# An eight-layer hybrid model on one core: weight loads inside the norms, lead counts by three engines, and 8 KB rows for the parts of q and k

### What is the reference?

```python
x = x + attn_a(_layernorm(x))      # 1: 16 heads of 8, scores plus -log1p(softplus(decay)*log1p(dist))
x = x + ffn0(_layernorm(x))        # 2: 7 experts, top 2, capacity; one shared expert
x = x + attn_b(_layernorm(x))      # 3: recurrent, 16 heads of 8
x = x + ffn0(_layernorm(x))        # 4
x = x + mqa(_layernorm(x))         # 5: 16 query heads of 64, one key head
x = x + ffn1(_layernorm(x))        # 6: 8 experts of 176, top 2, plus a gated shared one
x = x + retention(_layernorm(x))   # 7: 8 heads
x = x + ffn1(_layernorm(x))        # 8
```

```python
q, k, v = jnp.split(x @ w_attn, 3, axis=-1)
scores = jnp.einsum('bhqd,bhkd->bhqk', q, k) * (1.0 / jnp.sqrt(jnp.float32(D)))
att = jax.nn.softmax(scores + attn_mask[None], axis=-1)
y = jnp.einsum('bhqk,bhkd->bhqd', att, v)
```

### What does the change do?

The loads of each layer's weights move from a block of their own into the block of the norm; waits for what a layer needs go to the norm's end or to the first user (`here`). The norm's ScalarE part copies each batch between the roots. The lead counts of the semaphores are added by TensorE, ScalarE and VectorE, a third each, and X is loaded by batches, each with its own semaphore. In layer 1 the columns of the q and k weights are permuted on the host, the parts lie in DRAM as rows of 8 pairs by 512 tokens (8 KB), and are read by 12 loads a batch instead of 24, at other places of the order; the rows of ones in `ks` come by four loads, V is filled in the opening, and the softplus steps move behind the copies and cuts. The result is stored by batches inside the last layer. The other layers (`recurrent`, `attention_mqa`, `ffn1`) are changed as `ffn0` below.

```diff
+                    if came is not None:
+                        dve.wait_ge(came[b].sem, came[b].at(16))
...
+        if load is not None:
+            block.sync(load)
         @block.gpsimd
         def _(pool):
+            if pad is not None:
+                pad(pool)
...
-            for b in range(B):
+            def root(b):
                 act.wait_ge(var_ready.sem, var_ready.at(b + 1))
                 nc.scalar.activation(sd[:, b, :], ve[:, b, :], ACT.Sqrt).then_inc(std_ready.sem, 1)
-            for b in range(B):
+            def copy(b):
                 act.wait_ge(turned.sem, turned.at(b + 1))
+                if here is not None and b == 0:
+                    act.wait_ge(*here)
                 dst = xnT[:, b * T:(b + 1) * T]
                 if gain is None:
                     nc.scalar.activation(dst, tp[:, b, :], ACT.Copy).then_inc(entered.sem, 1)
                 else:
                     nc.scalar.activation(dst, tp[:, b, :], ACT.Identity, bias=shift, scale=gain).then_inc(entered.sem, 1)
+            root(0)
+            for b in range(1, B):
+                root(b)
+                copy(b - 1)
+            copy(B - 1)
         @block.tensor
         def _(pe):
             def score(b):
                 pe.wait_ge(entered.sem, entered.at(b + 1))
+                if here is not None and b == 0:
+                    pe.wait_ge(*here)
...
+        if store is not None:
+            @block.sync
+            def _(sp):
+                for c in range(B):
+                    sp.wait_ge(added.sem, added.at(c + 1))
+                    store(sp, c)
...
+        first = (("wqk", "re_wqk"), ("bqk", "re_bqk"), ("wv", "re_wv"), ("wg", "re_wg"), ("xq_cos", "xq_cos"), ("xq_sin", "xq_sin"),
+                 ("xk_cos", "xk_cos"), ("xk_sin", "xk_sin"))
+        then = (("wp", "re_wp"), ("bp", "re_bp"), ("decays", "decays"), ("parity", "parity"), ("kdec", "kdec"), ("qdec", "qdec"),
+                ("same_head", "same_head"), ("chunk_decay", "chunk_decay"), ("centre", "centre"))
+        def load(sp):
+            for n, key in first:
+                sp.dma_start(W[n][:, :] if len(W[n].shape) == 2 else W[n][:, :, :], D[key]).then_inc(big.sem, 16)
+            for i, key in enumerate(("re_bv", "re_bg")):
+                sp.dma_start(W["bvg"][:, i, :], D[key].broadcast_to([P, 256])).then_inc(big.sem, 16)
+            for n, key in then:
+                sp.dma_start(W[n][:, :] if len(W[n].shape) == 2 else W[n][:, :, :], D[key]).then_inc(small.sem, 16)
+            sp.wait_ge(big.sem, big.at(16 * (len(first) + 2)))
...
-CUTS = ((0, 0), (0, 1), (1, 0), (0, 2), (2, 0), (1, 1))
+RUNS = ((0, 3), (3, 2), (5, 1))
+CUTS = tuple((i, n) for n, (_, many) in enumerate(RUNS) for i in range(many))
...
-PER_LOAD = 2 * 2 * len(CUTS) * 16
+PER_LOAD = 2 * 2 * len(RUNS) * 16
+PER_STORE = 2 * 2 * 16
...
-def load_parts(sp, S, b, qs, ks, parts_q, parts_k):
+def load_parts(sp, S, b, run, qs, ks, parts_q, parts_k):
     loaded = S["loaded0"], S["loaded1"]
-    for c, (pq, pk) in enumerate(CUTS):
-        for dst, dram, part in ((qs, parts_q, pq), (ks, parts_k, pk)):
-            for e in range(2):
-                row = 64 * e + c * A_HD
-                sp.dma_start(dst[row:row + A_HD, b % 2, :, :],
-                             dram[part, :, b, :].rearrange("(h e d) t -> e d h t", e=2, d=A_HD)[e]).then_inc(loaded[b % 2].sem, 16)
+    first, many = RUNS[run]
+    for e in range(2):
+        rows = slice(64 * e + first * A_HD, 64 * e + (first + many) * A_HD)
+        sp.dma_start(qs[rows, b % 2, :, :].rearrange("p h t -> p (h t)"),
+                     parts_q[b, e, 0:many, :, :].rearrange("c d n -> (c d) n")).then_inc(loaded[b % 2].sem, 16)
+        sp.dma_start(ks[rows, b % 2, :, :].rearrange("p h t -> p (h t)"),
+                     parts_k[b, e, run, :, :].unsqueeze(0).broadcast_to([many, A_HD, A_PAIRS * T])).then_inc(loaded[b % 2].sem, 16)
...
-            for b in range(B):
+            def send_parts(b):
                 sp.wait_ge(parts_cut.sem, parts_cut.at(b + 1))
-                for i, dram in enumerate((parts_q, parts_k)):
-                    sp.dma_start(dram[:, :, b, :].rearrange("c p t -> p c t"), cut2[:, b % 2, i, :, :]).then_inc(cut_stored[b % 2].sem, 16)
-                if b < 2:
-                    sp.wait_ge(padded.sem, padded.at(2))
-                    sp.wait_ge(cut_stored[b].sem, cut_stored[b].at(2 * 16))
-                    load_parts(sp, S, b, qs, ks, parts_q, parts_k)
+                for e in range(2):
+                    for i, dram in enumerate((parts_q, parts_k)):
+                        sp.dma_start(dram[b, e, :, :, :].rearrange("c d (h t) -> (d h) c t", t=T),
+                                     cut2[64 * e:64 * e + 64, b % 2, i, :, :]).then_inc(cut_stored[b % 2].sem, 16)
+            send_parts(0)
+            send_parts(1)
+            sp.wait_ge(cut_stored[0].sem, cut_stored[0].at(PER_STORE))
+            for run in range(len(RUNS)):
+                load_parts(sp, S, 0, run, qs, ks, parts_q, parts_k)
+            send_parts(2)
+            send_parts(3)
             for half in cut_stored:
-                sp.wait_ge(half.sem, half.at(2 * 16 * (B // 2)))
+                sp.wait_ge(half.sem, half.at(PER_STORE * (B // 2)))
             for g in range(GROUPS):
                 send_maxima(g)
-                for nb in range(2, B):
-                    if g == GPB * (nb - 1):
+                for nb in range(1, B):
+                    run = g - GPB * (nb - 1)
+                    if run == 0 and nb >= 2:
                         sp.wait_ge(crossed.sem, crossed.at(6 * A_PAIRS * (nb - 1)))
-                        load_parts(sp, S, nb, qs, ks, parts_q, parts_k)
+                    if 0 <= run < len(RUNS):
+                        load_parts(sp, S, nb, run, qs, ks, parts_q, parts_k)
...
-            act.wait_ge(expd0.sem, expd0.at(1))
-            nc.scalar.activation(dt[:, :], dt[:, :], ACT.Exp, scale=-1.0).then_inc(expd0.sem, 1)
-            act.wait_ge(expd0.sem, expd0.at(2))
-            nc.scalar.activation(dt[:, :], dt[:, :], ACT.Ln, bias=1.0).then_inc(expd0.sem, 1)
-            act.wait_ge(padded.sem, padded.at(3))
             for b in range(B):
                 act.wait_ge(qk_ready.sem, qk_ready.at(b + 1))
                 if b >= 2:
...
                 act.wait_ge(vg_ready.sem, vg_ready.at(b + 1))
                 nc.scalar.activation(V[:, b * TPB:(b + 1) * TPB, 0:A_HEADS, 0:A_HD],
                                      st[:, b % 2, :].rearrange("p (n h c) -> p n h c", h=A_HEADS, c=A_HD), ACT.Copy).then_inc(vg_copied.sem, 1)
+            act.wait_ge(expd0.sem, expd0.at(1))
+            nc.scalar.activation(dt[:, :], dt[:, :], ACT.Exp, scale=-1.0).then_inc(expd0.sem, 1)
+            act.wait_ge(expd0.sem, expd0.at(2))
+            nc.scalar.activation(dt[:, :], dt[:, :], ACT.Ln, bias=1.0).then_inc(expd0.sem, 1)
...
-            for slot in range(2):
-                nc.gpsimd.memset(ks[:, slot, :, :], 1.0).then_inc(padded.sem, 1)
-            nc.gpsimd.memset(V[:, :, :, :], 1.0).then_inc(padded.sem, 1)
...
-            dve.wait_ge(expd0.sem, expd0.at(3))
-            nc.vector.tensor_tensor(softplus[:, :], softplus[:, :], dt[:, :], ALU.add).then_inc(expd0.sem, 1)
             for b in range(B):
                 dve.wait_ge(qk_copied.sem, qk_copied.at(b + 1))
                 if b >= 2:
-                    dve.wait_ge(cut_stored[b % 2].sem, cut_stored[b % 2].at(2 * 16 * (b // 2)))
+                    dve.wait_ge(cut_stored[b % 2].sem, cut_stored[b % 2].at(PER_STORE * (b // 2)))
                 c = cut2[:, b % 2, :, :, :]
                 split3(own, nc, qk[:, b % 2, :, :], rest2[:, :, :], c[:, :, 0, :], c[:, :, 1, :], c[:, :, 2, :]).then_inc(parts_cut.sem, 1)
                 dve.wait_ge(parts_cut.sem, parts_cut.at(b + 1))
+            dve.wait_ge(expd0.sem, expd0.at(3))
+            nc.vector.tensor_tensor(softplus[:, :], softplus[:, :], dt[:, :], ALU.add).then_inc(expd0.sem, 1)
...
+            def pad(pool):
+                nc.gpsimd.memset(V[:, :, :, :], 1.0).then_inc(padded.sem, 1)
+                pool.wait_ge(padded.sem, padded.at(1))
+            def load(sp):
+                sp.dma_start(w[:, :], D["at_w"]).then_inc(big.sem, 16)
+                for slot in range(2):
+                    for e in range(2):
+                        sp.dma_start(ks[64 * e + KC:64 * e + KM, slot, :, :].rearrange("p h t -> p (h t)"), ones).then_inc(big.sem, 16)
+                sp.dma_start(drow[:, :], D["at_decay"].broadcast_to([P, A_HEADS])).then_inc(big.sem, 16)
+                sp.dma_start(log_dist[:, :], D["log_dist"]).then_inc(big.sem, 16)
+                sp.dma_start(keep[:, :], D["keep"]).then_inc(big.sem, 16)
+                sp.dma_start(wo[:, :, :], D["at_wo"].rearrange("p (a n) -> p a n", a=1)).then_inc(big.sem, 16)
+                load_constants(sp)
+                sp.wait_ge(big.sem, big.at(9 * 16))
```

(168 more changed lines are left out.)

59 lines of the change are left out of this document (20 added, 39 removed).

### What did one profiled run look like?

The page is one execution under the profiler, slowest core; times in us unless marked ns, Lnnn a source line. Parts: engine busy times, 40 slices in busy tenths (PEclk is TensorE's granted clock), DMA queues, the critical chain, the costliest instruction groups (busy, mean ns, idle before and its releaser), DMA issues. The chain is left out here.

```text
span 1722.7 us, 21882 instructions
## 1 busy us (share of the span) xinstructions
PE 1404.5 (82%) x7738; PEld 787.3 (46%) x7738; DVE 1021.0 (59%) x2006; ACT 637.5 (37%) x1366; POOL 404.5 (23%) x362
## 2 busy tenths in 40 slices
PE   2268888879949967994799999997899868968998
PEld 1113223357623325663466666676444345643443
DVE  3468778664346875434598989862344466533544
ACT  1624434542213343221376766750412103214121
POOL 3112223325520002462243433310300001113000
PEclk9569889979979996997899999997899978958999
DMA  1421120050123205013011111102000010020000
GB/s 48 87 60 20 21 39 2 2 220 18 36 91 110 87 24 220 14 39 110 21 30 28 29 26 32 26 14 65 0 1 0 24 47 1 1 64 1 1 0 24
DMA packets 46088, 72.40 MB, mean 42 GB/s; under 512 B 10857, under 2 KB 27850, under 8 KB 45218
## 3 DMA queue, kind: packets, MB, share of 16 engines
q1 hardware_dynamic: 43298, 65.86, 13.4%
q0 software_dynamic: 2688, 5.21, 1.1%
HBM read 48.47 MB, written 14.29 MB: 36 GB/s over the span
## 5 line engine op out<-in xcount | busy, mean ns | idle before, releaser
L2300 ACT ACTIVATE pt<-st 128x512 f32<-128x512 f32 (+1 forms) x192 | 90.2, 522 | 129.6 <-PE st L2211 82.7
L186 PE MATMUL tp<-ident,xn 128*128 128x128 f32 x128 | 35.5, 433 | 123.9 <-DVE xn L119 123.9
L1860 ACT ACTIVATE prob<-sc,nmax 128x512 f32<-128x512 f32 (+3 forms) x256 | 131.6, 526 | 12.3 <-DVE nmax L1909 12.3
L1921 DVE TENSOR_SCALAR prob<-prob,inv 128x512 f32<-128x512 f32 (+3 forms) x256 | 128.2, 553 | 3.4
L1909 DVE TENSOR_REDUCE nmax<-sc 128x2 f32<-128x1024 f32 (+3 forms) x128 | 102.3, 819 | 35.0 <-PE sc L1811 34.7
L440 DVE TENSOR_TENSOR su<-sg,pu 128x512 f32<-128x512 f32 x78 | 53.6, 687 | 115.5 <-ACT sg L379 115.5
L1870 ACT ACTIVATE probT<-tp 128x1024 f32<-128x1024 f32 (+1 forms) x96 | 84.7, 882 | 88.2 <-PE tp L1821 88.2
L315 PE MATMUL po<-hid,Wd 128*128 128x512 f32 x208 | 110.5, 613 | 7.6 <-DVE hid L444 7.6
L304 PE MATMUL pa<-xnT,Wg 128*128 (+1 forms) x208 | 111.7, 620 | 4.8 <-ACT su L367 4.1
L2364 POOL TENSOR_TENSOR pt<-pt,weight 128x256 f32<-128x256 f32 x64 | 67.2, 1051 | 191.7 <-ACT pt L2300 191.7
L305 PE MATMUL pu<-xnT,Wu 128*128 (+1 forms) x208 | 109.9, 611 | 0.0
(11 more groups left out here) (348 smaller groups left out, 2889.2 us busy)
## 6 DMA issues: line engine op xcount, KB each, us to landing
vb<-v_rows SPq DMA_DIRECT2D x32, 256.0 KB, 5.1
shifted<-plain SPq DMA_DIRECT2D x128, 64.0 KB
Wg<-in_ff_wg SPq DMA_DIRECT2D x2, 2048.0 KB
Wu<-in_ff_wu SPq DMA_DIRECT2D x2, 2048.0 KB
Wd<-in_ff_wd SPq DMA_DIRECT2D x2, 2048.0 KB
outbox<-zeros SPq DMA_DIRECT2D x8, 512.0 KB, 5.0
back<-outbox SPq DMA_DIRECT2D x8, 512.0 KB, 5.9
qs<-parts_q SPq DMA_DIRECT2D x48, 64.0 KB
```

Source lines behind the costliest of these rows:

```text
L1860: ins = nc.scalar.activation(prob[:, s % 3, e, at:at + w], sc[:, s % 2, e, at:at + w], ACT.Exp, bias=nmax[:, s % 3, e, i:i + 1], accum_out ...
L1921: ins = nc.vector.tensor_scalar(p, p, inv[:, s % 3, e, i:i + 1], None, ALU.mult)
L2300: nc.scalar.activation(pt[:, p % 2, e, u * T:u * T + w], st[:, n % 3, 0:w], ACT.Exp).then_inc(expd.sem, 1)
```

### How long did it take before?

| what | number |
|---|---|
| median of three runs | 1720.87 us |
| the profiled execution: its own time | 1724.53 us |
| its span | 1722.7 us |
| TensorE busy, x7738 | 1404.5 us (82%) |
| VectorE busy | 1021.0 us (59%) |
| ScalarE busy | 637.5 us (37%) |
| GpSimd busy | 404.5 us (23%) |
| transfers | 72.40 MB, mean 42 GB/s; 45218 of 46088 packets under 8 KB |
| TensorE's mean granted clock | 0.895 of full speed |
| VectorE idle before the statistics: recurrent, multi-query | 5.1 us, 4.6 us |
| VectorE idle before the statistics: both ffn0 | 6.5 us in sum |
| last issue, of the result's store | 1717.26 us |

### What did the forecast say?

It took the cost to sit where engines wait for transfers and each other's start. Gains of 39 + 31 + 10 + 3 = 83 us gave 1638, taken as 1641 us because some waits only move; range 1620 to 1664.

### What happened to the run time?

The edit saved 4.0% of the run time.

The changed kernel takes 1651.7 us (median of four runs, 1650.93 to 1653.9) against 1720.7 us (1719.71 to 1725.89) timed beside it: a ratio of 0.9595, 95% interval 0.9574 to 0.9617, or 69 us less.

The account below looks back on a forecast made before the run.

Parts of the forecast that it names:

- The first norm near 8 us: Opening: VectorE starts the first norm near 8 us instead of 22.5, needing X and the identity alone.
- ScalarE's first copy near 24: Layer 1: with GpSimd's fill of V gone, ScalarE's first copy comes near 24 us; it had waited until 44.88.
- the cuts' end near 42: Layer 1: the three-way cuts of q and k follow VectorE's pace and end near 42 us.
- The first scores near 48 us: Layer 1: with twelve loads of 8 KB rows replacing 24, the first scores come near 48 us instead of 76.3.
- The tables near 63 us: Layer 1: ScalarE's weight tables, which the maxima must wait for, end near 63 us instead of 74.
- the crossed scores near 69: Layer 1: the maxima's rows go out at once and the crossed scores start near 69 us instead of 108.3.
- After that the pace is the same: Layer 1 after the first crossed scores: pace unchanged, so the 39 us gained by then stay.
- the 39 us forecast for layer 1: Opening and layer 1: crossed scores starting near 69 us instead of 108.3, then the same pace, gain 39 us.
- 31 us from the starts of the other norms: Layers 2 to 8: norms no longer wait for issues of weight loads, 31 us less in all.
- 10 us from the copies between the roots: Four layers with logits: logit products begin about 3 us sooner and end 2.5 sooner, 10 us in all.
- The last store: End of the kernel: the last store is a quarter as large, 3 us less.
- The way to the slow side: Layer 1: slow loads ahead of the maxima's rows stall four batches about 25 us each, about 1741 us; slower: chance 0.02.

### Why was the prediction right, and where its sum was not?

The outcome, 69 us less, has one main cause: engines stopped waiting for work on the queue of SyncE that they did not need yet, the issuing of loads and, at the start, the raising of semaphores. Two pieces show it. With the weight loads of layers 2 to 8 put back into blocks of their own, the kernel took 1683.2 us instead of 1651.7, so their place alone is worth 30 to 31.5 us. With the layout, the loads and the queue order of q and k put back, the first layer took 326.6 us, still 20.9 less than its 347.5 before. That agrees with ScalarE's first copy of q and k, which comes at 23.4 instead of 44.9 us: 14.2 us of it because the first norm starts at 8.3 instead of 22.5 us, the rest because GpSimd's fill of V no longer stands before it. No run undid these two or the moved softplus steps one by one. The new order of the queue in layer 1 gave another 8 us.

Point by point:

- The first norm near 8 us, ScalarE's first copy near 24, the cuts' end near 42: right (8.3, 23.4, 43.0).
- The first scores near 48 us, "twelve loads with 8 KB rows replace 24": this step failed. They came at 57.24. From the end of the first cut to the scores it took 26.4 us before and 28.7 after, of which the load itself, from first issue to scores, 22.6 and 22.0; it is now issued 3 us later behind the cut, after the next batch's stores. With the old layout, 24 loads and the old order put back it took 22.4 us, so the new layout brought nothing. Nor was it the stores beside the load: moved behind it, they left the scores at 57.21, while the sixteen transfer engines were busy to a share of 0.22, 0.16 and 0.13 over 44 to 56 us. That is the work of 2 to 3.5 engines, at an estimated 17 to 24 GB/s each; the old load kept some 9 engines busy (a share of 0.56) at 8 GB/s each. So each busy engine did move more with the long rows, but the load was spread over so few engines that nothing was left of it. I had counted loads and bytes, not over how many transfer engines a load spreads. Reading each copy of a part of k by itself brought 3 us. The Trainium skill, DMA: Bandwidth & Descriptors, section "Why a DMA increments its semaphore by 16 and not by 1", says that a transfer issued so uses the largest number of engines up to 16 that divides the outermost dimensions of both sides; by that rule, an estimate, loads of three and two copies get 3 and 2 engines. The small share agrees with that; that splitting them brought only 3 us shows that it is not the whole. What holds the split load at 19 us, with the stores beside it, stays open.
- The tables near 63 us and the crossed scores near 69: the tables ended at 61.8, and the crossed scores came at 74.8, late because the scores were. Of the 33.5 us gained by then 14.2 came from the queue's order: with the old order and layout the crossed scores came at 89.0. The other 19.3 came from the opening and the fills.
- "After that the pace is the same": this failed too. Three new waits of 4.1, 3.9 and 3.9 us appeared at the first scores of batches 1 to 3, for the last four loads of the batch, issued two groups behind the first. Issuing all twelve together is no cure: the wait moved to the maxima's rows and grew to 5.9, 6.4 and 7.1 us, and the kernel took 1659.8 us. A place between the two was not tried. Of the 39 us forecast for layer 1, 29.3 came.
- 31 us from the starts of the other norms: the sum was right (31.5 by the run that undid it), its parts were not. Both ffn0 layers were to give 2.5 us each for the start and 2.5 for the logits, and gave nothing that the profiles show (150.95 to 150.73 and 151.30 to 151.43). I had checked that the weights arrive in time only for ffn1. In ffn0 they are 6 MB; the first expert product of layer 2, 20.2 us behind the layer's first issue before, now waits 4.8 us for them and stands 19.7 us behind it. When it had to wait only for 4 MB, it stood at 15.2 us and the two layers got 2.7 and 3.4 us shorter: 6.1 of the 10 us forecast for them. That layers 5 and 6 gave more than forecast (6.8 for 4, 9.8 for 7) made up for half of it. That was luck, and layer 5's part is within what its length varies by with the same code (3 us).
- 10 us from the copies between the roots: mis-sized. With the copies put behind all roots the logit products of the ffn1 layers started 2 us later, not 3, and the kernel took 1655.4 us, 3.7 more, not clear of the noise, with layer 6 longer by 4.9 us, layers 7 and 8 together not longer, and both ffn0 unchanged.
- The last store: 3 us forecast. From its issue to the end it took 5.4 us before and 2.7 after, 2.8 us less.
- The way to the slow side, with long rows stalling every batch by 25 us, was six times too large, and its place was another: three batches waited 4 us, for the loads themselves and not for the maxima's rows behind them.
- A miscount without effect: ahead of the first norm the queue issued thirteen loads and then five more, not twelve.

The sum gave 83 us, of which the forecast took 3 off for waits that only move; the medians differ by 69 and the two profiled executions by 73.6. In the profiles layer 1 and the two ffn0 layers gave 20 us less than forecast, the others 10 us more. So the direction and the time held because most of the sum rested on idle times read from VectorE's row, while the terms that rested on how fast a load would land were the ones that failed: 48 us for 57, a pace without stalls, and the weights of ffn0.

### What carries over to other kernels?

Where a block ends only when all engines have ended, list what the queue does in it: each issue took 0.4 to 0.5 us of every engine's time there, and beside work that did not need it, it cost nothing seen here. But ask of each consumer what it waits for once its own chain is shorter; here two layers of eight lost their gain, and a wait for 4 MB instead of 6 gave 6.1 us of it back. When a small transfer that the critical chain needs shares an ordered queue with large ones, the order of issue sets the pace: all three placements tried here had waits, and the two that stalled the small transfer made the layer 8 us longer.

### What did the runs show of the hardware?

- Twelve loads with 8 KB rows were no faster than 24 with 1 KB rows: the same 1.5 MB took 22.6 us from first issue to first scores in 1 KB rows (53.76 to 76.32) and 22.0 in 8 KB rows (35.25 to 57.24). The share of the transfer engines was 0.56 at 74 GB/s with the short rows and 0.13 to 0.22 at 49 to 59 GB/s with the long ones: fewer engines, more from each, by the estimate above.
- With 141 semaphores raised on the queue of SyncE before it, the first issue was at 9.57 us; with three other engines sharing them, it is at 0.75 us, and the block ends at 8.3.
- TensorE's granted clock after a stall of 4 us: the windows of the changed kernel around the second one, and the 44 us behind it (length, busy time of each engine, then granted clock, transfer share and GB/s).

```profile
160.00:164.00 4.00, 2.07 (x16) 0.87 (x14) 2.67 (x7) 1.74 (x4) 1.27 (x1) 1.00 0.38 66
164.00:176.00 12.00, 9.72 (x45) 2.43 (x45) 5.66 (x8) 2.23 (x6) 1.99 (x2) 0.55 0.00 1
176.00:220.00 44.00, 38.65 (x287) 13.14 (x283) 37.20 (x56) 20.36 (x46) 11.98 (x12) 0.97 0.11 32
```

Behind a wait of 3.9 us the clock was at half speed (1.2 of 2.4 GHz) for most of the 12 us from 164 on, although TensorE was busy for 9.7 of them. Behind the wait that ended at 106.28 the mean of 104 to 116 us was 0.58. So such a wait may cost more than its own length; how much more, no run shows.
